# Norming the first half of the tokens inside the stage before, and working the first and last expert blocks half by half

**Profile.** One profiled execution on the slowest core, in us unless ns is written; L12 is line 12 of the kernel. 1 busy time (PEld: TensorE's weight loads), 2 busy tenths in 40 slices (PEclk: granted clock), 3 DMA queues, 4 the chain that ended last, 5 costly groups with the idle time before them and its releaser, 6 DMA issues. The chain is left out here.

```text
span 1945.9 us, 28348 instructions
## 1 busy us (share of the span) xinstructions
PE 1724.9 (89%) x9708; PEld 1401.4 (72%) x9708; DVE 1181.4 (61%) x2390; ACT 824.7 (42%) x1727; POOL 437.1 (22%) x345
## 2 busy tenths in 40 slices
PE   4479998999998999999878877799979999889997
PEld 3357876999997788887544445577769999768886
DVE  4653555888885354444565524866568888654444
ACT  1223335776775333333334441323226666433332
POOL 0011215545452112221300001155620000012221
PEclk7568998999998899999866766999999999879999
DMA  2003314000000112110100001001011000013331
GB/s 81 1 25 107 114 57 131 1 2 2 2 2 26 36 60 71 60 64 26 50 4 3 4 4 55 9 25 33 17 68 64 2 2 2 26 55 109 114 114 60
DMA packets 26589, 81.86 MB, mean 42 GB/s; under 512 B 4906, under 2 KB 5802, under 8 KB 25684
## 3 DMA queue, kind: packets, MB, share of 16 engines
q1 hardware_dynamic: 25732, 78.90, 12.8%
q10 hardware_dynamic: 720, 1.18, 0.2%
HBM read 78.58 MB, written 1.48 MB: 41 GB/s over the span
## 5 line engine op out<-in xcount | busy, mean ns | idle before, releaser
L569 POOL TENSOR_TENSOR f_w_lo<-f_raw,f_w_hi 128x768 fp32r<-128x768 f32 x74 | 137.4, 1857 | 825.7 <-ACT f_w_hi L509 825.7
L78 PE MATMUL psum<-h_hi,f_w_hi 128*128 128x512 f32 x592 | 240.2, 406 | 7.8 <-DVE h_lo L198 7.8
L80 PE MATMUL psum<-h_lo,f_w_hi 128*128 128x512 f32 x592 | 237.6, 401 | 0.0
L79 PE MATMUL psum<-h_hi,f_w_lo 128*128 128x512 f32 x592 | 237.2, 401 | 0.0
L586 DVE TENSOR_TENSOR f_gated<-f_silu,psum 128x512 f32<-128x512 f32 x148 | 101.7, 687 | 217.6 <-PE psum L80 217.6
L524 ACT ACTIVATE f_a_hi<-f_act 128x512 fp32r<-128x512 f32 x142 | 89.8, 632 | 326.0 <-DVE f_act L595 326.0
L600 DVE TENSOR_TENSOR f_a_lo<-f_act,f_a_hi 128x512 fp32r<-128x512 f32 x142 | 98.5, 693 | 99.1 <-ACT f_a_hi L524 99.1
L78 PEld LDWEIGHTS psum<-h_hi,f_w_hi 128*128 128x128 f32 x592 | 114.5, 193 | 35.1 <-issue 9.2
L80 PEld LDWEIGHTS psum<-h_lo,f_w_hi 128*128 128x128 f32 x592 | 113.8, 192 | 28.6
L79 PEld LDWEIGHTS psum<-h_hi,f_w_lo 128*128 128x128 f32 x592 | 113.9, 192 | 27.6
L78 PE MATMUL psum<-f_a_hi,f_w_hi 128*128 128x512 f32 x296 | 122.8, 415 | 7.8 <-DVE f_a_lo L600 7.8
(11 more groups left out here) (379 smaller groups left out, 4654.6 us busy)
## 6 DMA issues: line engine op xcount, KB each, us to landing
f_raw<-in_f_w SPq DMA_DIRECT2D x74, 384.0 KB, 3.1
f_spread<-f_stored_rows SPq DMA_DIRECT2D x31, 512.0 KB, 4.7
x_raw<-in_x_w SPq DMA_DIRECT2D x8, 768.0 KB, 4.4
l_raw<-in_l_w SPq DMA_DIRECT2D x14, 384.0 KB, 3.1
x_raw<-in_x_w SPq DMA_DIRECT2D x8, 640.0 KB, 4.3
f_spread<-f_stored_rows SPq DMA_DIRECT2D x4, 448.0 KB, 4.4
f_spread<-f_stored_rows SPq DMA_DIRECT2D x4, 384.0 KB, 3.9
f_spread<-f_stored_rows SPq DMA_DIRECT2D x4, 320.0 KB, 4.2
```

The lines of the kernel that those rows point to most:

```text
L78: pe.matmul(out, w_hi, v_hi, start=first, stop=False)
L79: pe.matmul(out, w_lo, v_hi, start=False, stop=False)
L80: return pe.matmul(out, w_hi, v_lo, start=False, stop=last)
L569: pool.tensor_tensor(w_lo[b % 2][:, :], raw[b % 2][:, :], f32(w_hi[b % 2][:, :]), ALU.subtract)\
```

**Old kernel.**

- median of 3 runs: 1946.82 us
- profiled execution: 1947.65 us, span 1945.9 us
- mean granted TensorE clock: 0.906 of full speed
- TensorE matmul busy: 1724.9 us (89%)
- VectorE busy: 1181.4 us (61%)
- ScalarE busy: 824.7 us (42%)
- GpSimd busy: 437.1 us (22%)

**Task.**

```python
    x = x + jnp.tanh(g_xattn[0]) * _L0_xattn_ref(_layernorm(x, axis=-1), ...)
    x = x + jnp.tanh(g_ffn[0]) * _L0_ffn_ref(_layernorm(x, axis=-1), ...)
    x = x + jnp.tanh(g_xattn[1]) * _L1_xattn_ref(_layernorm(x, axis=-1), ...)
    x = x + jnp.tanh(g_ffn[1]) * _L1_ffn_ref(_layernorm(x, axis=-1), ...)
    x = x + jnp.tanh(g_xattn[2]) * _L2_xattn_ref(_layernorm(x, axis=-1), ...)
    x = x + jnp.tanh(g_ffn[2]) * _L2_ffn_ref(_layernorm(x, axis=-1), ...)
    x = x + jnp.tanh(g_xattn[3]) * _L3_xattn_ref(_layernorm(x, axis=-1), ...)
    x = x + jnp.tanh(g_ffn[3]) * _L3_ffn_ref(_layernorm(x, axis=-1), ...)

...
    def _L1_ffn_ref(x, gate_kernel, w0_kernel, w1_kernel, wo_kernel):
...
        gate_logits = jnp.einsum('bsd,de->bse', x, gate_kernel)
        top_k_weights, top_k_indices = jax.lax.top_k(gate_logits, TOP_K)
    ...
        h0 = jnp.einsum('bsd,edm->bsem', x, w0_kernel)
        h1 = jnp.einsum('bsd,edm->bsem', x, w1_kernel)
        inter = jax.nn.silu(h0) * h1
        out = jnp.einsum('bse,bsem,emd->bsd', combine, inter, wo_kernel)
```

**Patch.** A new class holds the norm of one half. The norm of half 0 for the next stage is made inside the first and second expert layers and inside both 16-head attentions; the stage that follows then makes only the norm of half 1 (`begun`). The first three and the last six blocks (the last one where nothing follows) of an expert layer are worked first for half 0, then for half 1. Weight slots go from two to eight, raw weight buffers from two to three, and the sums come three units behind the projections; the first sum is issued after the seventh projection. Half 0 is added to x as soon as its last sum is made. The logits come after the first unit (where the layer makes its own norm) or the third. The excerpt has the core on TensorE; the other engines' lists are reordered to match.

```diff
+class HalfNorm:
...
+    def means(self, pe, k):
+        for c in range(CH):
+            last = pe.matmul(self.bank, k.mean_w[:, :], k.x[:, c, self.cols], start=(c == 0), stop=(c == CH - 1))
+        last.then_inc(self.mean_ready, 1)
+    def centre(self, dve, k):
+        dve.wait_ge(self.mean_ready, 1)
+        dve.tensor_tensor(self.cen, k.x[:, :, self.cols], self.bank.unsqueeze(1).to_broadcast([P, CH, HALF]),
+                          ALU.subtract).then_inc(self.centred, 1)
...
+    def squares(self, act):
+        act.wait_ge(self.centred, 1)
+        act.activation(self.sq, self.cen, ACT.Square).then_inc(self.squared, 1)
...
+    def rows(self, pe, k):
+        pe.wait_ge(self.rstd_ready, 1)
+        for t in range(4):
+            last = pe.transpose(self.bank[:, t * P:(t + 1) * P], self.rstd[:, t:t + 1].to_broadcast([P, P]),
+                                k.ident[:, :])
+        last.then_inc(self.row_ready, 1)
...
+    def scale(self, dve):
+        dve.wait_ge(self.squared, 1)
+        dve.wait_ge(self.row_ready, 1)
+        dve.tensor_tensor(self.cen, self.cen, self.bank.unsqueeze(1).to_broadcast([P, CH, HALF]), ALU.mult)\
+            .then_inc(self.normed, 1)
...
+    def low(self, dve, k):
+        dve.wait_ge(self.hi_ready, 1)
+        dve.tensor_tensor(k.h_lo[:, :, self.cols], self.cen, f32(k.h_hi[:, :, self.cols]), ALU.subtract)\
+            .then_inc(self.lo_ready, 1)
...
+    RAWS, SLOTS, RING, FILLS, HEAD = 3, 8, 6, 8, 3
+    tail = 6 if following else 1
     units = 2 * blocks
-    weighted = [fill_of[j // 2] is not None for j in range(units)]
+    order = [(b, half) for half in range(2) for b in range(HEAD)]
+    order += [(b, half) for b in range(HEAD, blocks - tail) for half in range(2)]
+    order += [(b, half) for half in range(2) for b in range(blocks - tail, blocks)]
+    first_of, last_of = [order.index((b, 0)) for b in range(blocks)], [order.index((b, 1)) for b in range(blocks)]
+    half_end = [order.index((blocks - 1, half)) for half in range(2)]
+    weighted = [fill_of[b] is not None for b, _ in order]
+    apart = 4 if begun else 2
+    logits_at = 2 if begun else 0
...
+    def done(n):
+        return 0 if n < 6 else (1, 3, 5)[n - 6] if n < 9 else min(units, n - 2)
...
-        return k.bank[1] if j == 1 else k.bank[4]
+        return k.bank[1] if j == apart else k.bank[4]
...
+    raw = [k.sb(f"{tag}_raw{s}", [P, BLOCK], F32) for s in range(RAWS)]
...
+    gated = [k.sb(f"{tag}_gated{s}", [P, HALF], F32) for s in range(RING)]
+    act32 = [k.sb(f"{tag}_act32{s}", [P, HALF], F32) for s in range(3)]
...
+    second = HalfNorm(k, f"{tag}_second", 1, k.bank[6], k.cen[:, :, HALF:TOK], k.sq[:, :, HALF:TOK]) if begun else None
+    early = HalfNorm(k, f"{tag}_early", 0, k.bank[6], k.cen[:, :, 0:HALF], k.sq[:, :, 0:HALF]) if following else None
...
-            for j in range(units):
-                project(j)
-                if j == 1:
-                    route()
+            if begun:
+                second.means(pe, k)
+                logits(0)
+            else:
+                norm_tensor(pe, k)
+            for n in range(units + 3):
+                if n < units:
+                    project(n)
+                if begun and n == 0:
+                    second.variances(pe, k)
+                if begun and n == 1:
+                    second.rows(pe, k)
+                if n == logits_at:
+                    if not begun:
+                        logits(0)
+                    logits(1)
+                if n == apart:
+                    turn_weights()
+                if n == 6:
                     clear_y(0)
-                    if shared:
-                        add_y(0)
-                elif j == 2:
-                    turn_weights()
                     clear_y(1)
-                    if not shared:
-                        add_y(0)
-                    add_y(1)
-                elif j > 2:
-                    add_y(j - 1)
-            add_y(units - 1)
+                for m in range(done(n - 1), done(n)):
+                    add_y(m)
+                if following and n == half_end[0] + 4:
+                    pe.wait_ge(k.x_ready, CH)
+                    early.means(pe, k)
+                if following and n == half_end[0] + 5:
+                    early.variances(pe, k)
+                if following and n == half_end[0] + 6:
+                    early.rows(pe, k)
...
+            def add_x(half):
+                cols = slice(half * HALF, (half + 1) * HALF)
+                dve.wait_ge(y_done, half_end[half] + 1)
+                for c in range(CH):
+                    dve.scalar_tensor_tensor(k.x[:, c, cols], y[c][half][:, :], k.gates[:, gate:gate + 1],
+                                             k.x[:, c, cols], ALU.mult, ALU.add).then_inc(k.x_ready, 1)
...
+                if following and n == half_end[0] + 3:
+                    add_x(0)
+                if following and n == half_end[0] + 7:
+                    early.scale(dve)
+                if following == "parts" and n == half_end[0] + 8:
+                    early.low(dve, k)
+            if not following:
+                add_x(0)
+            add_x(1)
...
+    early = HalfNorm(k, f"{tag}_early", 0, k.bank[6], early_cen[:, :, :], early_sq[:, :, :])
+    early_at = 60 if normed else 52
+    second = HalfNorm(k, f"{tag}_second", 1, k.bank[3], k.cen[:, :, HALF:TOK], k.sq[:, :, HALF:TOK]) if begun else None
...
-            norm_tensor_means(pe, k)
-            if normed:
+            if begun:
+                second.means(pe, k)
                 key_unit(0)
-            norm_tensor_vars(pe, k, var_banks)
-            if normed:
+                second.variances(pe, k)
+                project(0)
                 key_unit(1)
-            else:
-                prepare_left(0)
-            norm_tensor_rows(pe, k)
-            prepare_vo(0)
-            if normed:
+                second.rows(pe, k)
+                prepare_vo(0)
                 turn_unit(0)
+                project(1)
+                stats(0)
...
+                if j == early_at:
+                    if normed:
+                        pe.wait_ge(keys_lo_ready, units)
+                    pe.wait_ge(y_added, 2 * CH)
+                    early.means(pe, k)
+                if j == early_at + 2:
+                    early.variances(pe, k)
+                if j == early_at + 5:
+                    early.rows(pe, k)
...
+                    pe.wait_ge(second.normed, 1)
...
 def l0_ffn(k, a):
-    ffn_phase(k, "f0", "sigmoid_top4", [128] * 16, 128, 17, 4, a["f0_w"], a["f0_router"], a["f0_bias"])
+    ffn_phase(k, "f0", "sigmoid_top4", [128] * 16, 128, 17, 4, a["f0_w"], a["f0_router"], a["f0_bias"],
+              begun=False, following="parts")
 def l1_ffn(k, a):
-    ffn_phase(k, "f1", "softmax_top2", [512] * 8, 0, 32, 5, a["f1_w"], a["f1_router"], None)
+    ffn_phase(k, "f1", "softmax_top2", [512] * 8, 0, 32, 5, a["f1_w"], a["f1_router"], None,
+              begun=True, following="plain")
 def l3_ffn(k, a):
-    ffn_phase(k, "f3", "group_top4", [176] * 16, 352, 25, 7, a["f3_w"], a["f3_router"], None)
+    ffn_phase(k, "f3", "group_top4", [176] * 16, 352, 25, 7, a["f3_w"], a["f3_router"], None,
+              begun=True, following=None)
 def l1_xattn(k, a):
-    xattn_phase(k, "x1", True, 1, a["x1_w"], a["x1_wk"], a["x1_gq"], a["x1_gk"])
+    xattn_phase(k, "x1", True, 1, a["x1_w"], a["x1_wk"], a["x1_gq"], a["x1_gk"], begun=True)
 def l3_xattn(k, a):
-    xattn_phase(k, "x3", False, 3, a["x3_w"], None, None, None)
+    xattn_phase(k, "x3", False, 3, a["x3_w"], None, None, None, begun=False)
```

More of the change, by code:

```diff
@@ L302, in row_owners, with ffn_phase @@
     return out
-def ffn_phase(k, tag, kind, widths, shared, blocks, gate, weights, router, bias):
+def ffn_phase(k, tag, kind, widths, shared, blocks, gate, weights, router, bias, begun, following):
     nc = k.nc
@@ L365, in ffn_phase @@
     comb_rows = k.sb(f"{tag}_comb_rows", [P, TOK], F32)
-    spread = [k.sb(f"{tag}_spread{s}", [P, TOK], F32) for s in range(3)]
+    spread = [k.sb(f"{tag}_spread{s}", [P, TOK], F32) for s in range(FILLS)]
     stored_rows = nc.dram_tensor(f"{tag}_stored_rows", (rows, TOK), F32, kind="Internal").ap()
@@ L389, in loads_to @@
     def loads_to(fill):
-        return sum(len(fills[n]) for n in range(filled_first, fill + 1) if n % 3 == fill % 3)
+        return sum(len(fills[n]) for n in range(filled_first, fill + 1) if n % FILLS == fill % FILLS)
     with nc.Block() as block:
@@ L404, in spread_rows @@
                     sp.wait_ge(rows_stored, 16)
-                if fill >= 3:
-                    sp.wait_ge(act_ready, weighted_to(last_unit(fill - 3)))
+                if fill >= FILLS:
+                    sp.wait_ge(act_ready, weighted_to(last_unit(fill - FILLS)))
                 for e, r0, r1 in fills[fill]:
-                    sp.dma_start(spread[fill % 3][r0:r1, :], stored_rows[e, :].partition_broadcast(r1 - r0))\
```

(147 more changed lines are left out.)

186 lines of the change are left out of this document (118 added, 68 removed).

**Forecast.** TensorE was taken to bound the expert loops, leaving only the stage starts (some 98 us lost) to gain from. Gains of 10, 11, 4, 6, 5 and about 2 us sum to 38 us, giving 1908 us, range 1882 to 1932.

**Outcome.** Run time went up by 1.4%.

The changed kernel takes 1971.54 us (median of 4 runs, 1964.85 to 1976.63) against 1944.70 us for the kernel before (4 runs): a ratio of 1.0139, interval 1.0104 to 1.0173. It is slower by some 27 us where 38 us less were forecast.

What follows compares the result with a forecast made beforehand.

Steps and rivals of the forecast that it cites:

- in the steady expert loop the change had nothing to take away: Expert loops: TensorE is the limit, busy 49 us of 49 at clock 1.00, VectorE near half; no gain there.
- The strongest way to the slow side: New heads and tails: in-order VectorE and ScalarE queues stall, 2 or 3 us per unit pair, about 1960 us; slower 0.05.
- The forecast gain of 38 us: Sum of the gains at the stage starts, somewhat over a third of some 98 us lost there by TensorE.
- Second expert layer: Start of this stage, 22 us of TensorE idle time and clock loss: a gain of 10 us.
- Last expert layer: Start of this stage, 26 us of TensorE idle time and clock loss: a gain of 11 us.
- First expert layer: Start of this stage, 21 us of idle time and clock loss: gains 5 us, its own norm not being moved.
- Second attention: Start of this stage, 11 us of loss: gains 6 us; splitting of weights on GpSimd and ScalarE remains.
- Rotary attention: Start of this stage, 18 us of idle time and clock loss: gains 4 us; its table chain remains.
- Earlier addition of half 0 to x: Adding half 0 to x earlier: a gain of about 2 us.
- three blocks on half 0 cover the norm of half 1: Stage starts: three blocks projected on half 0 cover the second half's norm chain, which stays.
- two projections beside routing: Wait for routing weights, 11.9 us in all: two projections instead of one run beside routing, hiding perhaps 3 us more.
- I allow for no further gain: Attentions: the moved norm lands where VectorE is busy 42.5 us of 49; no gain beyond the listed terms.

**Why the prediction was wrong.**

**What made the kernel slower: a GpSimd operation that moved onto VectorE's critical operation.** The prediction said that in the steady expert loop the change had nothing to take away, and went on as if it could not add anything there either. That step failed. ScalarE now splits a weight block before it makes the high part of the activations, so GpSimd's 1.85 us subtraction runs just when VectorE makes the low part. VectorE then waits for GpSimd to end: 1.93 instead of 0.69 us in every second unit. The product of gate and up stands behind it, TensorE waits for it 49 times, and a block of weights takes 8.95 instead of 8.39 us, an estimated 49 x 0.56 = 27 us. With ScalarE's split put after the activations' high part, and nothing else changed, the kernel took 1941.45 us instead of 1971.54: 30 us, more than the whole loss. That the estimate equals the net loss of 27 us is partly chance: in the changed kernel's trace the three expert layers are 23.8 us longer than before and the two 16-head attentions 16.5 us, while other stages are 18.3 us shorter. With GpSimd's subtraction replaced by a plain write and ScalarE's order as changed, the low part took 0.69 us, the block 8.39 us and the kernel 1947.41 us. The Trainium skill states this rule ("SBUF — State Buffer", section "Who interferes with whom"): a VectorE instruction with two SBUF inputs contends with a GpSimd instruction that reads SBUF, not with one that only writes it. The traces agree: low part and weighting, with two SBUF inputs, were held to 1.93 and 1.97 us; the product, with one input from PSUM, took 0.69 us beside the same subtraction in the kernel before and 0.68 us in the kernel with the split put back; beside the plain write the low part took 0.69 us.

**The strongest way to the slow side.** It was named as stalls of the in-order queues on the inserted norm and the longer backlog, two or three microseconds per unit pair of the new heads and tails, to about 1960 us. The in-order queue did carry the delay on, but the source was neither of these, and the place was the middle blocks, at 0.56 us each. With the backlog and the order of VectorE's queue kept, the kernel with ScalarE's split put back lost nothing in the loop (8.38 us per block). That the time named here lay nearer to the measured 1971.54 us than the forecast did is luck.

**The forecast gain of 38 us.** With ScalarE's split put back, the kernel stands at 0.9994 of the time before (0.9970 to 1.0018), so the rest of the change is worth about nothing. The terms, by the stage lengths in one trace of that kernel against one of the kernel before:
- Second expert layer: 10 us were forecast; it is 4.7 us shorter (304.7 against 309.4).
- Last expert layer: 11 us were forecast; 3.2 us (248.9 against 252.1).
- First expert layer: 5 us were forecast; none (190.4 against 190.3).
- Second attention: 6 us less were forecast; 8.0 us more (327.6 against 319.6). Last attention: no change was forecast; 8.7 us more (255.8 against 247.1).
- Rotary attention: 4 us were forecast; its length went from 256.7 to 241.6 us in one trace and to 258.4 in another with the same code of that stage, with a mean granted clock of 0.72, 0.78 and 0.70, so the term can't be read from these runs.
- Earlier addition of half 0 to x: 2 us were forecast; no run parts it from the rest.

Without the rotary attention, the stages add up to 5.8 us more than before in this trace. So the even median may owe something to the clock of the rotary attention; that is not shown.

**Why the heads gained so little.** The prediction held that three blocks on half 0 cover the norm of half 1, and that two projections beside routing hide perhaps 3 us more. The first part is nearly true (in the last expert layer TensorE still waits 2.1 us for the low part of half 1) and was the wrong thing to count. In that layer projections begin 7.5 us after the stage's start instead of 17.5, but the norm of half 1 is interleaved with them and ends at 23.0 us, where both halves together had ended at 18.6; the logits need all tokens, so the routing weights come at 42.6 us instead of 45.4. The changed kernel issues every sum behind them; TensorE's wait for them grew from 6.8 to 7.8 us there. That the sums follow the routing in this order is shown: with ScalarE's split put back and three of the five operations of the ranking left out, that wait fell from 6.4 to 0.8 us and the first sum came 6.0 us earlier. What then limits the stage, which gained only 3.9 us, is open.

The order itself may have a cost that neither the prediction nor the experiments looked at. The first two blocks of the last expert layer belong to the shared expert, and their sums need no routing weights. The kernel before issued the first of them 32.5 us after the stage's start, ahead of the weights:

```profile
1719.22 0.99 PE L78 MATMUL psum<-f_a_hi,f_w_hi 128*128 128x512 f32 x1
...
1731.78 0.29 DVE L278 TENSOR_TENSOR f_comb<-f_chosen,f_total 128x128 f32<-128x128 f32 x1
```

In the changed kernel the first sum comes 55.7 us after the start. Its low part stands in VectorE's queue behind the weighting of the first routed block, and that waits for the DMA that spreads the routing weights. So it is in the kernel with ScalarE's split put back:

```profile
1751.32 0.69 DVE L730 TENSOR_TENSOR f_act<-f_gated,f_spread 128x512 f32<-128x512 f32 x1 [4.96 <-DMA f_spread<-f_stored_rows]
1751.93 1.28 DVE L736 TENSOR_TENSOR f_a_lo<-f_gated,f_a_hi 128x512 fp32r<-128x512 f32 x2
...
1752.76 0.47 PE L78 MATMUL psum<-f_a_hi,f_w_hi 128*128 128x512 f32 x1 [3.51 <-ACT f_a_hi L642]
```

The wait put down to ScalarE ends with that low part, 1.44 us after the weighting began, and the changed kernel and the one with the shorter ranking show the same 1.44 us. What it would bring to issue the shared expert's sums earlier, no run shows.

**Why the attentions lost.** "The norm's work is moved, not removed; so I allow for no further gain" should have been a charge. With the early norm taken out of both attentions, they became 5.9 and 6.9 us shorter, and of the expert layers behind them one became 3.9 us longer and the other 0.9 us shorter: in these traces the moved norm cost its hosts 12.8 us and saved 3.0 us behind them. In all the kernel took 1966.76 us, against 1971.54, which the spread of the runs does not tell apart. Why each attention is still some 2 us longer than before stays open. Part of the charge is the clock: in the second attention it fell to 0.50 for about 7 us behind a wait of 1.30 us and sixteen one-column matmuls, which had stood at a stage's start before, where the clock was low anyway (in the kernel before a mean of 0.78 and 0.68 in the first 8 and the next 10 us of the second expert layer). With the early norm left out it stayed at 1.00 through the last 15 us of that attention.

**What to carry to other kernels.**

When an order changes on one engine, look at what the engine behind it then runs beside: here ScalarE's order set GpSimd's start, and GpSimd held VectorE. Compare the mean duration of the same group before and after; an operation of unchanged shape that grew may be held up, and the timelines of the other engines show what ran at its start. Before moving work ahead, follow what the first thing that can't be moved ahead waits for (here routing, which needs all tokens), see that work which does not need it (here the shared expert's sums) isn't queued behind it, and charge the host stage for what it takes in.

**What the runs showed of the hardware that had not been expected.**

- A VectorE operation that is held by GpSimd shows as a longer busy time, not as idle time: 1.93 us for a 128x512 operation that takes 0.69 us free. GpSimd's own operation took 1.84 to 1.85 us in either case. VectorE's busy share of 63% is therefore partly waiting.
- The rotary attention, with the same code of that stage, took from 241.4 to 258.5 us in five traces. TensorE's busy time and granted clock move with it:

```profile
944.00:1185.60 241.60, 184.94 (x1288) 107.98 (x1288) 135.43 (x160) 95.75 (x117) 21.13 (x16) 0.78 0.04 13
```

```profile
924.60:1183.00 258.40, 203.19 (x1288) 116.94 (x1288) 136.62 (x159) 95.66 (x117) 21.11 (x16) 0.70 0.04 12
```

```profile
919.70:1161.10 241.40, 182.77 (x1288) 106.78 (x1288) 136.68 (x160) 95.67 (x117) 21.11 (x16) 0.79 0.04 13
```

  These are the changed kernel, the one with the split moved back and the one with the shorter ranking: same number of matmuls, 18 to 20 us of TensorE time apart, with VectorE and ScalarE busy for the same time within 1.3 us. The traces of the other two experiments fit in: 258.5 us at a clock of 0.70 and 246.6 at 0.75. So the length of this stage goes with the granted clock, by some 17 us, which is more than any single term of the prediction; why the clock differs between the kernels is not shown.
